# More, earlier filler matmuls behind the channel GEMM, and the dropped rows shared by three engines, in a fused RWKV and mixture-of-experts kernel

## The chip, the cores and the metric

One core of a Trainium2 chip. The metric is the time of one execution on the device in microseconds (us). Five engines run their own queues in order and meet through semaphores: TensorE (PE in the profile), VectorE (DVE), ScalarE (ACT), GpSimd (POOL) and SyncE (SP, which only issues transfers here).

## The reference

The input x is 2 sequences of 2048 tokens with 128 channels. A time-mixing block, a channel-mixing block and an expert block follow each other:

```python
h = layer_norm(x, ln1_g, ln1_b); hp = shift(h)
k = (h * mix_k + hp * (1 - mix_k)) @ w_tk          # the same with mix_v, w_tv for v
r = sigmoid((h * mix_r + hp * (1 - mix_r)) @ w_tr)
x1 = x + r * wkv(time_decay, time_first, k, v)      # a recurrence over the tokens
h2 = layer_norm(x1, ln2_g, ln2_b); hp2 = shift(h2)
kk = square(relu((h2 * cmix_k + hp2 * (1 - cmix_k)) @ w_ck))      # 128 -> 512
x2 = x1 + sigmoid((h2 * cmix_r + hp2 * (1 - cmix_r)) @ w_cr) * (kk @ w_cv)
x3 = norm(x + x2)                                   # norm: no gain, no bias
gates = softmax(x3 @ wg); idx = argmax(gates)       # 8 experts, top 1
loc = rank of the token among those of its expert; kept if loc < 512
y = gate * (gelu(x3 @ w1[idx] + b1[idx]) @ w2[idx] + b2[idx]) if kept else 0
out = norm(x3 + y)
```

All is float32. A token that is over its expert's capacity of 512 is dropped: its output is norm(x3).

## The kernel before

The 4096 tokens are worked in eight chunks of 512 (four tiles of 128), chunks 0 to 3 for the first sequence and 4 to 7 for the second. The recurrence is done with hardware scans along the tokens. Each chunk runs through some forty steps on four engines. The order of the steps on each engine is written out by hand in `ORDER` (L59): a list of `step:chunk` for each engine, which `run` (L315) turns into calls. Buffers are double, so a step of chunk c waits for the readers of chunk c - 2.

The steps that matter below:

- VectorE: `p2`, `zz`, `zs`, `zm` (sum of the blocks and statistics for the third norm), `x3` (the normed rows, L1012), `r0`, `r1`, `rc`, `ri`, `oh` (argmax and one-hot), `r2`, `r3`, `r4` (rank, gate and slot; the slot's index `sidx` at L1073), `wl` (residual of w1), `xd` (x + x1).
- TensorE: `cv` (the second channel GEMM), `x3` (transposes, L1170), `lg` (logits, L1267), `oh` (ranks by a triangular matrix, L1279 to L1283), `hot` (filler, L1291) and `keep` (filler, L1297).
- ScalarE: `x3` (copy of the transposed rows), `r1` (exponentials), `wh` (w1 rounded).
- GpSimd: `zm` (rstd by a power, L412), `xx` (x + x1 for chunks 0 to 3, L462), `r4` (scatter of the rows to `disp` in DRAM, one indirect transfer for each tile, L481).

The last chunk is cut into two halves from the third norm on, so the router works in nine groups, 0 to 8; groups 7 and 8 have two tiles each.

After its list, TensorE runs `WARM` wide filler matmuls (L1304) and then the experts: `expand` transposes an expert's 512 rows, `first` is the first GEMM as three float32r products of rounded parts and residuals, `second` the second. `expand(e)` waits for `e_in[e]`, the load of the expert's rows from `disp`, which SyncE issues (L370) when all nine groups are scattered. A float32 matmul of filler is two instructions in the trace.

Dropped rows need no expert. Their output is the normed row scaled once more (`drop_scale` on VectorE computes the scale `dsc`, and the scaling of a chunk is four instructions). Every row is scaled and written by SyncE (L377, semaphore `dout`); the rows of kept tokens are written over afterwards by indirect transfers from GpSimd (`send`, L502), of which the first waits until all eight transfers of `dout` have landed. ScalarE scales chunks 0 to 5 (L679) and VectorE chunks 6 and 7 (L1152). SyncE takes the chunks in order.

After the router's list GpSimd computes some rstd of the experts' norm (`RSTD_ON`) and sends.

Of the kernel before, what the change touches and what calls it, by code (L numbers as in the profile page):

```python
# [1390 lines left out]
```

## Time and profile before

| | us |
|---|---|
| median of three executions | 256.48 |
| lowest and highest | 253.59, 258.11 |
| the profiled execution, its own time | 257.06 |
| its span, first to last instruction | 255.3 |
| TensorE busy | 226.3 (89%) |
| VectorE busy | 199.1 (78%) |
| ScalarE busy | 173.5 (68%) |
| GpSimd busy | 154.4 (60%) |
| mean granted TensorE clock | 0.952 of 2.4 GHz |

Busy time is the sum over the instructions of an engine; a matmul counts until its modelled end, so neighbours overlap and the start-to-start time is the better price for one of a row. Positions are us from the span's start.

### The profile page before, as it was taken

What the parts mean: (1) busy time and instruction counts of PE and PEld (TensorE: products, weight loads), DVE (VectorE), ACT (ScalarE), POOL (GpSimd) and SP (SyncE); (2) the same over time, 40 slices, a digit from 0 to 9 for tenths busy, and PEclk for the clock granted to TensorE, in tenths of its full rate; (3) what the DMA queues carried; (4) which work ended last, traced back from release to release, by engine and by line L of the source; (5) the groups of instructions that cost most, each with busy time, mean ns of one, the idle gap of its engine ahead of it and who ended that gap; (6) DMA issues with size and microseconds to landing.
All of it is one profiled execution on the core that took longest, in us unless ns stands there. A gap on an engine that the chain in (4) does not pass through costs nothing. (4 is left out here: it accounts for less than half of the span.)

```text
span 255.3 us, 4450 instructions
## 1 busy us (share of the span) xinstructions
PE 226.3 (89%) x1351; PEld 173.8 (68%) x1351; DVE 199.1 (78%) x708; ACT 173.5 (68%) x303; POOL 154.4 (60%) x206
## 2 busy tenths in 40 slices
PE   5989999999999899999989998789999999998400
PEld 5838547486459666868685867778499999987400
DVE  3889999999999999999996898464217776778710
ACT  2169998999979998999778963127455577558200
POOL 4399589889962051774877887653001675776670
PEclk9999999999999999999999999759999999999855
DMA  6970000000000000010199611003980010110110
GB/s 197 310 284 3 1 0 0 4 1 0 0 0 3 0 0 4 10 33 3 40 328 334 167 43 33 14 19 95 325 266 4 20 48 29 38 35 28 37 51 6
DMA packets 20455, 17.94 MB, mean 70 GB/s; under 512 B 2290, under 2 KB 16135, under 8 KB 20432
## 3 DMA queue, kind: packets, MB, share of 16 engines
q1 hardware_dynamic: 18240, 13.97, 18.4%
q0 software_dynamic: 2048, 3.67, 4.4%
q8 instruction: 11, 0.18, 0.3%
q14 instruction: 12, 0.10, 0.1%
q10 hardware_dynamic: 144, 0.02, 0.1%
HBM read 9.76 MB, written 8.45 MB: 71 GB/s over the span
## 5 line engine op out<-in xcount | busy, mean ns | idle before, releaser
L481 POOL DMA_INDIRECT disp<-rows,sidx x32 | 35.1, 1097 | 12.7 <-issue 8.8
L411 POOL TENSOR_SCALAR lnw<-mv 128x4 f32<-128x4 f32 (+1 forms) x29 | 11.2, 387 | 47.1 <-DVE mv L738 46.0
L412 POOL TENSOR_TENSOR rs<-lnw,mhalf 128x4 f32<-128x4 f32 (+1 forms) x29 | 33.5, 1154 | 2.4
L1251 PE MATMUL ps_cv<-wcv_sb,kk 128*128 128x128 f32 x256 | 30.4, 276 | 0.3 <-DVE z L977 0.2
L1227 PE MATMUL ps_h<-cx,wck_sb 128*128 128x512 f32 x64 | 30.5, 600 | 0.2 <-DVE cx L932 0.2
L1251 PEld LDWEIGHTS ps_cv<-wcv_sb,kk 128*128 128x128 f32 x256 | 29.4, 192 | 1.3 <-issue 0.9
L502 POOL DMA_INDIRECT out_dram<-xn,tid x20 | 19.8, 990 | 8.4 <-issue 4.8
L707 ACT ACTIVATE kk<-ps_h,vcol 128x512 f32<-128x512 f32 x16 | 11.0, 688 | 20.2 <-PE ps_h L1345 20.1
L639 ACT ACTIVATE kk<-ps_h 128x512 f32<-128x512 f32 x32 | 17.7, 589 | 2.7 <-PE ps_h L1227 2.7
L430 POOL TENSOR_SCALAR xn<-x_raw,rs,nmr 128x128 f32<-128x128 f32 x28 | 18.1, 658 | 0.8
L642 ACT ACTIVATE kk<-kk 128x1024 f32<-128x1024 f32 x16 | 16.9, 1058 | 0.5
L1227 PEld LDWEIGHTS ps_h<-cx,wck_sb 128*128 128x128 f32 x64 | 11.0, 190 | 9.0 <-issue 6.7
L1175 PE MATMUL ps_vr<-hT,wm_sb 128*128 128x512 f32 x32 | 16.5, 598 | 0.0
L1176 PE MATMUL ps_vr<-hT,wm_sb 128*128 128x512 f32 x32 | 16.3, 592 | 0.0
L502 POOL DMA_INDIRECT out_dram<-x2n,tid x12 | 12.0, 996 | 5.1 <-DVE x2n L1142 2.5
L732 DVE BATCH_NORM_STATS2 st<-z 128x6 f32<-128x128 f32 x64 | 14.2, 280 | 0.4
L1319 PEld LDWEIGHTS ps_cv<-w_sb,kk 128*128 128x128 f32 x112 | 13.0, 192 | 0.8 <-ACT kk L707 0.5
L422 POOL TENSOR_SCALAR nmr<-mv 128x4 f32<-128x4 f32 x15 | 6.4, 425 | 11.9 <-DVE mv L738 11.6
L1319 PE MATMUL ps_cv<-w_sb,kk 128*128 128x128 f32 x112 | 13.2, 276 | 0.1
L541 ACT ACTIVATE hT<-ps_ta,vcol 128x512 f32<-128x512 f32 x8 | 6.1, 768 | 10.5 <-PE ps_ta L1170 10.5
L1319 PEld LDWEIGHTS ps_cr<-w_sb,kk 128*128 128x128 f32 x112 | 13.0, 192 | 0.3
L1319 PE MATMUL ps_cr<-w_sb,kk 128*128 128x128 f32 x112 | 13.1, 275 | 0.0
(198 smaller groups left out, 639.0 us busy)
## 6 DMA issues: line engine op xcount, KB each, us to landing
disp<-fill SPq DMA_DIRECT2D x8, 260.0 KB, 4.8
x_raw<-disp SPq DMA_DIRECT2D x8, 260.0 KB, 4.3
x_raw<-in_x_dram SPq DMA_DIRECT2D x8, 256.0 KB, 5.1
w_sb<-in_w_dram SPq DMA_DIRECT2D x8, 256.0 KB, 6.5
out_dram<-rows SPq DMA_DIRECT2D x8, 256.0 KB, 5.6
EF<-in_w_dram SPq DMA_DIRECT2D x4, 256.0 KB, 3.9
AB<-in_w_dram SPq DMA_DIRECT2D x4, 256.0 KB, 6.0
disp<-rows,sidx POOLq DMA_INDIRECT x32, 2.5
```

Of the source, the lines that this page charges most:

```text
L412: last = g.tensor_tensor(dst, w, mhalf[:, 0:w.shape[1]], ALU.pow)
L430: last = g.tensor_scalar(dst(j), src(j), rs[:, k, p, j:j + 1], nmr[:, k, p, 1, j:j + 1], ALU.mult, ALU.add)
L481: g.indirect_dma_start(out=disp[:, :], out_offset=bass.IndirectOffsetOnAxis(ap=sidx[q % 2][:, j:j + 1], axis=0), in_=rows[:, qt[q] + j, :] ...
L502: g.indirect_dma_start(out=out_rows, out_offset=bass.IndirectOffsetOnAxis(ap=tid[:, e, j0 + j:j0 + j + 1], axis=0), in_=eo[u % NEO][:, j, ...
L639: a.activation(kk[p][:, f, 0:ntok[c]], ps_h[f % 2][:, 0:ntok[c]], ACT.Relu).then_inc(s("relu"), 1)
L642: a.activation(both, both, ACT.Square).then_inc(s("kka"), 1)
L732: last = v.bn_stats(st[k][i % 2][:, j, :], src(j))
L1175: t_.matmul(dst[:, 0:ntok[c]], wm_sb[:, r, 0, :], hT[c % 2][:, 1:ntok[c] + 1], start=True, stop=False)
L1176: t_.matmul(dst[:, 0:ntok[c]], wm_sb[:, r, 1, :], hT[c % 2][:, 0:ntok[c]], start=False, stop=True)\
L1227: t_.matmul(ps_h[f % 2][:, 0:ntok[c]], wck_sb[:, f * P:(f + 1) * P], cx[c % 2][:, 0:ntok[c]], start=True, stop=True).then_inc(s("hmm"), 1)
L1251: last = t_.matmul(ps_cv[:, j * C:(j + 1) * C], kk[c % 2][:, f, (j0 + j) * TILE:(j0 + j + 1) * TILE], wcv_sb[:, f, :], start=(f == 0), sto ...
L1319: last = t_.matmul(e_bank(u)[:, j * C:(j + 1) * C], kk[p][:, f, t], w2_sb[:, e, f, :], start=(f == 0), stop=(f == FB - 1))
```

## The change

- `KEEP` becomes sixteen groups of four filler matmuls, from nine groups of four; `WARM` becomes 5, from 7.
- `DROP_ON = "PPPPAADD"`: GpSimd scales the dropped rows of chunks 0 to 3, behind its last scatter, ScalarE those of 4 and 5, VectorE those of 6 and 7. SyncE waits for each chunk by the semaphore of its engine.
- The orders of all four engines are new. The same steps stand in them, apart from the seven more `keep`.

```diff
-DROP_ON_DVE = 2
+DROP_ON = "PPPPAADD"
-KEEP = [4, 4, 4, 4, 4, 4, 4, 4, 4]
-WARM = 7
+KEEP = [4] * 16
+WARM = 5
 ORDER = dict(
...
-    r3:4 r4:4 wl:2 xd:6 ck:7 wl:3 p2:6 r0:5 r1:5 rc:5 ri:5 oh:5 zz:6 zs:6 zm:6 r2:5 xd:7 r3:5 r4:5 wl:4
-    x3:6 wl:5 p2:7 zz:7 wl:6 zs:7 wl:7 p2:8 zm:7 zz:8 r0:6 r1:6 rc:6 zs:8 ri:6 zm:8 oh:6 x3:7 r2:6 r3:6
-    r4:6 x3:8 r0:7 r1:7 r0:8 x2d:5 x2d:6 rc:7 r1:8 ri:7 oh:7 r2:7 r3:7 rc:8 r4:7 ri:8 oh:8 n1:7 r2:8
-    x2d:7 r3:8 r4:8""",
+    wl:1 r2:4 wl:2 r3:4 wl:3 r4:4 ck:7 wl:4 p2:6 r0:5 x2d:7 r1:5 rc:5 ri:5 oh:5 n1:6 zz:6 zs:6 zm:6 wl:5
+    r2:5 r3:5 r4:5 x3:6 wl:6 p2:7 xd:7 zz:7 wl:7 zs:7 n1:7 p2:8 zm:7 zz:8 r0:6 r1:6 zs:8 rc:6 zm:8 x3:7
+    ri:6 oh:6 r2:6 r3:6 r4:6 x3:8 r0:7 r1:7 rc:7 ri:7 oh:7 r0:8 r1:8 r2:7 rc:8 ri:8 r3:7 oh:8 r4:7 r2:8
+    r3:8 r4:8""",
...
-    x3:6 cv:8 lg:6 oh:6 keep:0 x3:7 lg:7 x3:8 keep:1 lg:8 keep:2 oh:7 oh:8 keep:3 keep:4 keep:5 keep:6
-    keep:7 keep:8""",
+    x3:6 cv:8 lg:6 keep:0 keep:1 x3:7 oh:6 keep:2 keep:3 x3:8 lg:7 keep:4 lg:8 oh:7 keep:5 keep:6 keep:7
+    keep:8 oh:8 keep:9 keep:10 keep:11 keep:12 keep:13 keep:14 keep:15""",
...
-    x2a:6 wh:0 x1m:6 r1:3 wh:1 x3:4 kk1:6 kk2:6 cr:6 x2a:7 x3a:3 wh:2 wh:3 r1:4 wh:4 wh:5 x1m:7 x3:5
-    r1:5 kk1:7 x3a:4 kk2:7 wh:6 cr:7 wh:7 x3a:5 x3a:6 x3a:7 x3a:8 x3:6 r1:6 x3:7 x3:8 r1:7 r1:8""",
+    x2a:6 x3a:3 x1m:6 wh:0 x3:4 r1:3 kk1:6 kk2:6 cr:6 x2a:7 wh:1 wh:2 r1:4 wh:3 x1m:7 x3:5 wh:4 wh:5
+    wh:6 wh:7 r1:5 x3a:4 kk1:7 kk2:7 cr:7 x3a:5 x3:6 x3a:6 r1:6 x3a:7 x3:7 x3:8 x3a:8 r1:7 r1:8""",
...
@@ sync
-                if c < NCH - DROP_ON_DVE:
-                    sp.wait_ge(s("drop"), c + 1)
-                else:
-                    sp.wait_ge(s("dropv"), c + 1 - (NCH - DROP_ON_DVE))
+                sp.wait_ge(*drop_done(c))
...
@@ gpsimd, behind run("pool", ...)
+            for c in range(NCH):
+                if DROP_ON[c] != "P":
+                    continue
+                pool.wait_ge(s("dsc"), 1)
+                for q in runs[c]:
+                    pool.wait_ge(scat[q], 16 * qn[q])
+                for k in range(t0[c], t0[c] + nt[c]):
+                    last = g.tensor_scalar(rows[:, k, 0:C], rows[:, k, 0:C], dsc[:, 2, k:k + 1], 0.0, ALU.mult, ALU.add)
+                last.then_inc(drop_by["P"], 1)
...
@@ scalar
-            for c in range(NCH - DROP_ON_DVE):
-                drop_rows(c)
+            for c in range(NCH):
+                if DROP_ON[c] == "A":
+                    drop_rows(c)
```

The steps `x2d`, `x3a`, and `xx`, `xd`, `n1` of chunks that another engine has, are empty in both kernels.

## Rows read from the trace of the kernel before

**Rows 1.** The page: granted TensorE clock in 40 slices of 6.4 us, in tenths.

```profile
PEclk9999999999999999999999999759999999999855
```

**Rows 2.** Busy time by stage: length, PE, PEld, DVE, ACT, POOL, granted clock, DMA share, GB/s.

```profile
20.00:130.00 110.00, 106.69 (x587) 73.05 (x587) 108.49 (x306) 101.82 (x173) 73.36 (x96) 1.00 0.04 12
130.00:158.00 28.00, 26.86 (x197) 21.83 (x197) 23.99 (x103) 20.36 (x38) 22.48 (x25) 1.00 0.61 180
158.00:162.50 4.50, 2.47 (x25) 2.15 (x24) 4.07 (x26) 0.61 (x2) 2.10 (x5) 1.00 0.03 12
162.50:172.40 9.90, 8.65 (x45) 8.50 (x46) 4.68 (x37) 2.19 (x5) 5.90 (x6) 0.50 0.07 21
...
182.50:238.00 55.50, 54.28 (x378) 48.73 (x377) 36.68 (x144) 33.54 (x50) 28.91 (x32) 1.00 0.23 71
```

**Rows 3.** TensorE in order of time, 157 to 183: start, length, line, out<-in, [idle before].

```profile
157.89 0.96 PE L1267 MATMUL ps_cr<-wg_sb,x3T 128*128 128x8 f32 x8
160.40 0.19 PE L1279 MATMUL ps_cr<-oh,tri 128*128 128x32 bf16 x1 [1.55 <-DVE oh L1045]
...
163.60 1.92 PE L1297 MATMUL ps_h<-ident 128*128 128x128 f32 x8
165.31 0.86 PE L1267 MATMUL ps_k<-wg_sb,x3T 128*128 128x8 f32 x4
...
169.39 0.19 PE L1279 MATMUL ps_k<-oh,tri 128*128 128x16 bf16 x1 [1.25 <-DVE oh L1045]
...
169.49 7.15 PE L1297 MATMUL ps_h<-ident 128*128 128x128 f32 x48
176.48 6.17 PE L1304 MATMUL ps_h<-wck_sb,ident 128*128 128x512 f32 x14
182.49 0.60 PE L1170 MATMUL ps_ta<-ident,x_raw 128*128 128x128 f32 x4
```

**Rows 4.** SyncE's transfers; the first load's time from issue to landing; landings of the rows.

```profile
176.09 3.80 SPq L370 DMA_DIRECT2D x_raw<-disp  x8
179.93 7.21 SPq L377 DMA_DIRECT2D out_dram<-rows  x8
...
x_raw<-disp SPq DMA_DIRECT2D x1, 260.0 KB, 2.6
...
DMA to landing us min/median/max: 2.2/3.7/5.9
```

**Rows 5.** Filler early in the kernel at full clock, and what follows it.

```profile
19.48 3.51 PE L1291 MATMUL ps_h<-ident 128*128 128x128 f32 x30
22.82 0.60 PE L1170 MATMUL ps_ta<-ident,xn 128*128 128x128 f32 x4
```

**Rows 6.** VectorE: the rows of group 7, and the last index.

```profile
160.27 0.60 DVE L1012 TENSOR_SCALAR rows<-z,mv,rs 128x128 f32<-128x128 f32 x2
...
170.37 0.16 DVE L1073 SCALAR_TENSOR_TENSOR sidx<-slot,pen 128x2 uint32<-128x2 f32 x1
```

**Rows 7.** GpSimd in order of time, from the scatter of group 7.

```profile
169.88 0.97 POOL L481 DMA_INDIRECT disp<-rows,sidx  x1 [2.34 <-DVE sidx L1073]
...
173.69 0.97 POOL L481 DMA_INDIRECT disp<-rows,sidx  x1 [0.30 <-issue]
...
198.47 1.06 POOL L502 DMA_INDIRECT out_dram<-xn,tid  x1 [2.06 <-DVE xn L1142]
```

**Rows 8.** The scalings, and GpSimd's scale of one tile (duration ns min/median/max).

```profile
173.64 7.12 ACT L679 ACTIVATE rows<-rows,dsc 128x128 f32<-128x128 f32 x24 [5.28 <-DVE dsc L958]
...
L430 POOL TENSOR_SCALAR xn<-x_raw,rs,nmr x28: 447/457/2018, 12.6 to 70.4; 128x128 f32<-128x128 f32 x28
```

**Rows 9.** VectorE beside GpSimd's add, and the next operation of its kind.

```profile
62.57 1.26 POOL L462 TENSOR_TENSOR x_raw<-x_raw,x 128x512 f32<-128x512 f32 x1
...
62.75 1.64 DVE L839 TENSOR_TENSOR LS<-LS,G 128x512 f32<-128x512 f32 x1
...
64.50 0.69 DVE L875 TENSOR_TENSOR Y<-Ax,V 128x512 f32<-128x512 f32 x1
```

More of the change, by code:

```diff
@@ new lines @@
+    dve="""ln1:0 ln1m:0 n1:0 ln1:1 ln1m:1 ln1:2 ln1:3 ln1m:2 m1:0 m2:0 m3:0 ln1m:3 ln1:4 s:0 m1:1 m2:1 d1:0
+    ln1:5 d2:0 ln1m:4 m3:1 bv:0 aa:0 s:1 df:0 yq:0 m1:2 yy:0 d1:1 ry:0 m2:2 d2:1 ln1m:5 x1:0 m3:2 x1s:0
+    x1m:0 ln1:6 s:2 m1:3 bv:1 m2:3 aa:1 m3:3 df:1 d1:2 yq:1 xd:0 n1:1 d2:2 ck:0 x2d:0 yy:1 ry:1 s:3 bv:2
+    aa:2 x1:1 x1s:1 df:2 x2d:1 x1m:1 yq:2 ln1m:6 yy:2 d1:3 m1:4 ry:2 m2:4 d2:3 ln1:7 p2:0 x1:2 n1:2 m3:4
+    x1s:2 ck:1 n1:3 x1m:2 n1:4 s:4 ln1m:7 bv:3 zz:0 aa:3 df:3 m1:5 zs:0 m2:5 d1:4 x2d:2 yq:3 m3:5 yy:3
@@ new lines @@
+    zm:0 m1:6 ry:3 d2:4 ck:2 m2:6 x1:3 m3:6 x3:0 bv:4 x1s:3 x1m:3 aa:4 df:4 s:5 yq:4 yy:4 p2:1 ry:4 d1:5
+    s:6 zz:1 r0:0 zs:1 r1:0 x1:4 rc:0 zm:1 ri:0 x1s:4 oh:0 d2:5 x1m:4 m1:7 ck:3 m2:7 bv:5 x3:1 r2:0 m3:7
+    x2d:3 d1:6 r3:0 p2:2 d2:6 xd:1 aa:5 df:5 zz:2 yq:5 yy:5 zs:2 r0:1 xd:2 ry:5 zm:2 r1:1 rc:1 s:7 ri:1
+    xd:3 bv:6 x2d:4 x1:5 x3:2 ck:4 aa:6 oh:1 x1s:5 r4:0 x1m:5 p2:3 r2:1 df:6 xd:4 yq:6 zz:3 yy:6 d1:7
+    ry:6 zs:3 r3:1 d2:7 r0:2 x1:6 r1:2 rc:2 zm:3 n1:5 x1s:6 ck:5 x1m:6 ri:2 r4:1 oh:2 x3:3 bv:7 p2:4
@@ new lines @@
+    r3:8 r4:8""",
+    pe="""ln1m:0 hot:0 kmm:0 vmm:0 ln1m:1 hot:1 kmm:1 rmm:0 hot:2 ln1m:2 vmm:1 hot:3 kmm:2 rmm:1 hot:4 hot:5
+    ln1m:3 ry:0 hot:6 vmm:2 kmm:3 rmm:2 hot:7 x1m:0 vmm:3 ln1m:4 cr:0 ck:0 ry:1 kk1:0 kmm:4 rmm:3 cv:0
+    ry:2 x1m:1 vmm:4 ln1m:5 cr:1 rmm:4 kmm:5 ln1m:6 ck:1 vmm:5 x1m:2 kmm:6 kk1:1 cr:2 ry:3 ck:2 ln1m:7
+    rmm:5 x3:0 cv:1 lg:0 kk1:2 kmm:7 x1m:3 ry:4 vmm:6 cv:2 oh:0 ck:3 cr:3 x3:1 kk1:3 rmm:6 lg:1 x1m:4
+    vmm:7 ry:5 cv:3 x3:2 ck:4 oh:1 kk1:4 cr:4 rmm:7 lg:2 x1m:5 ry:6 cv:4 ck:5 oh:2 x3:3 kk1:5 cr:5 lg:3
@@ new lines @@
+    ry:7 x1m:6 cv:5 x3:4 ck:6 oh:3 kk1:6 cr:6 lg:4 x3:5 x1m:7 oh:4 cv:6 lg:5 ck:7 oh:5 kk1:7 cr:7 cv:7
+    x3:6 cv:8 lg:6 keep:0 keep:1 x3:7 oh:6 keep:2 keep:3 x3:8 lg:7 keep:4 lg:8 oh:7 keep:5 keep:6 keep:7
+    keep:8 oh:8 keep:9 keep:10 keep:11 keep:12 keep:13 keep:14 keep:15""",
+    act="""ln1m:0 ln1m:1 m3:0 vmm:0 s:0 rmm:0 d2:0 m3:1 ln1m:2 vmm:1 s:1 x3a:0 rmm:1 d2:1 ln1m:3 m3:2 vmm:2 s:2
+    rmm:2 x1m:0 m3:3 ln1m:4 d2:2 x2a:0 x2a:1 vmm:3 kk1:0 kk2:0 s:3 rmm:3 cr:0 d2:3 x1m:1 m3:4 vmm:4
@@ new lines @@
+    ln1m:5 cr:1 s:4 x3a:1 rmm:4 ln1m:6 x2a:2 kk1:1 x1m:2 vmm:5 m3:5 kk2:1 d2:4 kk1:2 m3:6 x3:0 cr:2
+    x3a:2 ln1m:7 rmm:5 s:5 x2a:3 kk2:2 s:6 x1m:3 d2:5 r1:0 x2a:4 vmm:6 kk1:3 m3:7 x3:1 cr:3 kk2:3 rmm:6
+    d2:6 x1m:4 s:7 vmm:7 r1:1 x3:2 kk1:4 kk2:4 cr:4 x2a:5 x1m:5 d2:7 r1:2 rmm:7 kk1:5 x3:3 kk2:5 cr:5
+    x2a:6 x3a:3 x1m:6 wh:0 x3:4 r1:3 kk1:6 kk2:6 cr:6 x2a:7 wh:1 wh:2 r1:4 wh:3 x1m:7 x3:5 wh:4 wh:5
+    wh:6 wh:7 r1:5 x3a:4 kk1:7 kk2:7 cr:7 x3a:5 x3:6 x3a:6 r1:6 x3a:7 x3:7 x3:8 x3a:8 r1:7 r1:8""",
@@ L259, in rwkv_moe_kernel @@
             abin abexp th v_sb thr bv ascan df q y ry ryT x1 ln2_st ln2_mv x2nT h2T cx ck hmm relu crmm
-            thc cvmm p2 zz ln3_st ln3_mv drop x3T_mm x3T lgmm r0 r1 rexp rsum rgate rcand ridx oh rankmm
+            thc cvmm p2 zz ln3_st ln3_mv x3T_mm x3T lgmm r0 r1 rexp rsum rgate rcand ridx oh rankmm
             ohs rloc8 rloc rslot rsub sidx e_T e_x e_xlo e_w1hi e_w1lo e_h e_g e_y e_yb e_z e_st e_mv e_norm
-            e_tid newton dropv e_rstv e_sd e_rb efneg abneg""".split()
+            e_tid newton e_rstv e_sd e_rb efneg abneg""".split()
         for n_ in names:
@@ L271, in rwkv_moe_kernel @@
         x3_by = {e: sem(f"x3{e}") for e in sorted(set(X3_ON))}
+        drop_by = {e: sem(f"drop{e}") for e in sorted(set(DROP_ON))}
         scat = [sem(f"scat{q}") for q in range(NQ)]
@@ L325, in xx_done, with drop_done @@
             return xx_by[XX_ON[c]], XX_ON[:c + 1].count(XX_ON[c])
+        def drop_done(c):
+            return drop_by[DROP_ON[c]], DROP_ON[:c + 1].count(DROP_ON[c])
         def x2n_done(c):
@@ L679, in drop_rows @@
                     last = a.activation(rows[:, k, 0:C], rows[:, k, 0:C], ACT.Copy, scale=dsc[:, 2, k:k + 1])
-                last.then_inc(s("drop"), 1)
-            for c in range(NCH - DROP_ON_DVE):
-                drop_rows(c)
+                last.then_inc(drop_by["A"], 1)
+            for c in range(NCH):
+                if DROP_ON[c] == "A":
+                    drop_rows(c)
             def x_hi(e):
@@ L1146, in _ @@
             drop_scale()
-            for c in range(NCH - DROP_ON_DVE, NCH):
+            for c in range(NCH):
+                if DROP_ON[c] != "D":
+                    continue
                 dve.wait_ge(s("dsc"), 1)
@@ L1152, in _ @@
                     last = v.tensor_scalar(rows[:, k, 0:C], rows[:, k, 0:C], dsc[:, 2, k:k + 1], None, ALU.mult)
-                last.then_inc(s("dropv"), 1)
+                last.then_inc(drop_by["D"], 1)
             rest(0)
```

30 lines of the change are left out of this document (5 added, 25 removed).

## The prediction

> **What bounds the kernel now.** I read the views in this order: the strip of the page, a table of stages, then the instructions of each engine in the one stage where all engines are thin. In the strip of the granted clock the reader is to see one dip in slices 26 and 27, long before the last instructions [rows 1]. The stage table shows what stands around it. From 20 to 130 us VectorE is busy 108.49 of 110 us and TensorE 106.69; from 130 to 158 they are busy 23.99 and 26.86 of 28. From 182.5 to 238 TensorE is busy 54.28 of 55.5. Between them lie 24.5 us in which the router's last tiles are ranked, scattered and read back, and there the granted clock is 0.50 for 9.9 us, that is 1.2 GHz instead of 2.4 [rows 2].
>
> TensorE's own list shows what ends that stage. The logits of router group 6 begin at 157.89; then the engine waits 1.55 us for a one-hot, runs a little, and from 162.5 its clock is at the lower level. It comes back at 172.4, in the middle of 48 filler instructions. The filler and the 14 wide filler instructions (WARM) run without a pause up to the expert's first transpose at 182.49, and no wait is shown before that transpose [rows 3]. Was the data there? The first load of the dispatched rows is issued at 176.09 and landed 2.6 us later [rows 4], at 178.7. So the filler, not the data, sets the start of the experts: it is 3.8 us late. From 182.5 on TensorE is the bound to the end of its work, and the last sends on GpSimd follow from that. An earlier start of the experts moves the end by as much.
>
> **The change, part by part.**
>
> *Filler behind the last channel GEMM.* KEEP goes from 36 to 64 matmuls, each two instructions: 72 to 128. At the full clock 30 such instructions take 22.82 - 19.48 = 3.34 us, 0.111 each [rows 5]; at the half clock eight take 165.31 - 163.60 = 1.71 us, 0.214 each [rows 3]. WARM goes from 14 to 10 instructions of (182.49 - 176.48)/14 = 0.43 us [rows 3]: 4.3 us instead of 6.0, a gain of 1.7.
>
> What matters most is where the groups are put. Two of them now run at once behind lg:6, from about 158.7 (the eight logit matmuls of 157.89 take some 0.8 us), where the engine idled 1.55 us; they last 16 x 0.111 = 1.8 us, to 160.5. By then VectorE is almost ready with x3:7, which it now runs before ri:6 and oh:6. Before, it ran x3:7 at 160.27, behind oh:6 [rows 6]. So the hole in front of the fall of the clock is closed, the others are 0.2 to 0.3 us, and I take it that the clock stays at 2.4 GHz. Nothing in the trace shows what amount of work is enough. The nearest rows are the earlier stretches, of which 130 to 158 us was busy for 96% at 1.00, and the one before the fall, 158 to 162.5, with 2.47 of 4.5, 55% [rows 2]. With 1.8 us more it is 95%.
>
> *The sum on TensorE with the clock held*, from 158.7: 16 groups x 8 x 0.111 = 14.2 us; two pairs of transposes (0.3 each: four are 0.60), two sets of logits (half of the 0.86 at half clock) and three sets of ranks of 0.1 (169.39 to 169.49), 1.7 us together [rows 3]; WARM 4.3; waits for x3:7, oh:6, x3:8 and the like, 0.2 to 0.3 each, 0.8 (an estimate; bounds 0.3 and 2.0). That is 158.7 + 14.2 + 1.7 + 4.3 + 0.8 = 179.7, against 182.49: 2.8 us earlier.
>
> *Is the data there by 179.7?* The router's chain, step by step. oh:7 is ranked at about 165.2 (x3:8 turned at 163.3, logits 163.6, five dependent VectorE operations of 0.2). Four groups of filler (5 to 8) follow, 32 x 0.111 = 3.6 us, so the ranks of oh:8 stand at 169.0, though VectorE has had that one-hot ready since about 166.8. Before they stood at 169.39 [rows 3]. This filler costs the chain 2 us that it hides nowhere, yet the chain is not last. sidx:8 comes 1.0 us after the ranks (169.39 to 170.37 [rows 3, 6]), at 170.0. GpSimd scatters four times for group 6, twice for 7, twice for 8, 1.27 us apart. Before, it waited 2.34 us for sidx:7; now sidx:7 is there at 167.0. GpSimd was free of group 6 at 169.88 - 2.34 = 167.54; the 0.60 us of x3:7 ahead of oh:6 make that 168.1, and with 0.3 of issue the first of the pair starts at 168.4 instead of 169.88. The last two wait for sidx:8 until 170.9, so the last starts at 172.2 instead of 173.69 [rows 7]. SyncE's first load starts 2.4 us behind it (173.69 to 176.09), at 174.6, and lands at 177.2. The experts need it at 179.7: 2.5 us of slack. Filler stays what is late, and the gain is 2.8, not more. If filler were shorter by that slack, the data would be next.
>
> *Dropped rows.* ScalarE's 24 scalings (7.12 us from 173.64) become 8; GpSimd gets 16, VectorE keeps 8 [rows 8]. ScalarE's part was hidden: it ended at 180.8, under TensorE's filler, and its next operation waited for TensorE. Gain zero, but with the experts 2.8 us earlier the old split would have ended just when ScalarE is wanted, at about 180.3, so the new one keeps the way free. GpSimd's 16 stand behind its last scatter, from 173.2. The nearest rows, its per-partition scale of a 128x128 tile, have a median of 0.457 us and a maximum of 2.018 [rows 8]; I take the median, since VectorE, which could contend, is idle for most of 174 to 181. That is 7.3 us, to 180.5. Queued behind them on GpSimd are the first expert's rstd and the first send (198.47 before) [rows 7]. SyncE waits for chunk 0 first, so all eight output transfers stand behind GpSimd; but the loads of the dispatched rows are ahead of them in that queue and lose nothing. With chunk 3 at 180.5 the last four are issued 0.9 us apart (7.21/8), by 184.1, and land at the latest 5.9 us on, 190.0; the send wants them at 198.47 - 2.8 = 195.7 [rows 4, 7]. Cover: 5.7 us. Cost zero.
>
> *GpSimd beside VectorE.* While GpSimd ran its tensor_tensor at 62.57, VectorE's add took 1.64 us where the next of that kind takes 0.69 [rows 9]. The GpSimd scalings will do this to VectorE's eight scalings, of which nobody waits. The expert's first residual (xlo) starts at about 181, when they have ended; if they have not, it costs up to 0.5 us, one GpSimd scaling. The Trainium skill (GPSIMD Engine Reference, Key points) limits such contention to VectorE instructions in a 2-port mode or with two SBUF inputs; the residual reads one input from PSUM, so by that rule it pays nothing even then, and the sum would stay at 2.8.
>
> *New orders.* In the first 130 us VectorE has 1.5 us of idle time in 110, so an order of the same operations can win or lose little by waits: up to about 1 us there. The stretched operations are the other part. GpSimd's four adds (xx) stand at other places in its queue, and each may stretch a VectorE operation by 0.95 us or none: 3.8 us in all, of which the trace has some already. So the orders may give up to 3 or take as much. From 130 to 158 the queue of VectorE changes only in single pairs: xd:7 moves ahead into 155 to 158 in place of a residual of w1, and xd:6 goes earlier. ScalarE now does w1 rounds 6 and 7 ahead of kk1:7, four in a row; it has 7.6 us of idle time in these 28 [rows 2], and the steps for chunk 7 wait for TensorE there: cost 0 to 0.3. The moved xx and xd pass no DMA. I take zero for the orders, with -3 and +2.5 as ends.
>
> **Sum.** The profiled execution took 257.06 us, 1.8 more than its span of 255.3: 257.06 - 2.8 = 254.3. It is 0.6 above the median, 256.48, so the median becomes 253.7. The executions before spread from 253.59 to 258.11. With the clock held the old filler would end 3 to 4 us sooner (28 slow filler instructions at 0.103 less each, and the logits and the wait between them), so the fastest may be one in which it did not fall; then the change mainly makes the good case regular, and its own extra filler is what is left.
>
> **The rivals.**
>
> *The clock falls again.* For it: the trace shows how quickly it fell with 2 us of holes; waits of 0.2 to 0.3 remain. Each us at 1.2 GHz does about half the filler, so costs 0.48 us ((0.214 - 0.111)/0.214). From 2.8/0.48 = 5.8 us of low clock on the kernel is slower than before. With the old 9.9 us: four groups before oh:8 take 5.7 to 6.5 us instead of 3.6, and the end of filler comes at about 184, 1.5 us later than before: 258.0. If WARM too ran low, 4.3 more, 262. Against it: the hole at 158.85 is what the new groups fill.
>
> *The orders bring more.* The stretched operations vanish and the waits of 130 to 158 (4 us of VectorE) shrink: 3 us more, 250.7. For it: they are real idle time of a bound engine. Against it: TensorE is busy 26.86 of 28 us there, and would be late next.
>
> *The drop holds up the sends.* It decides when GpSimd needs over (195.7 - 5.9 - 3.6 - 173.2)/16 = 0.81 us for a scaling. At 2.018 it ends at 205.5 and the first send comes at 215; 32 sends, 1.27 us apart, and four rstd of 1.3 last 46 us more, to 261, and with a landing of 2.2 and the 1.8 outside the span the time is 265 or more. Against it: the median of 0.457.
>
> *The orders lose* what the filler gains: 256.5.
>
> **How the numbers follow.** Clock held, filler ends at 179.7: 0.55 (253.7, own range 252.2 to 255.3). Orders bring more: 0.17 (249.5 to 252.2). Clock falls again: 0.14 (256 to 262). Orders lose: 0.10 (255.3 to 257.5). Sends held up: 0.04. The range 250.4 to 258.4 leaves out about 2 in 10. Two per cent, 5.1 us, is what a measurement tells from no change: below 251.35 faster, above 261.6 slower. Faster 0.17, within 0.76, slower 0.07.
>
> **What would show it.** Right: granted clock 1.00 from 158 to 183; first TensorE transpose of x_raw at 179 to 180.5, without a wait before it; last scatter starting near 172; ScalarE's scalings 8 in 2.4 us; GpSimd's over before 183; first send no later than 196. Wrong: a stretch of 0.50; the first transpose waiting for a DMA; TensorE reaching lg:6 (157.89 before) more than 1 us earlier or later, which would be the orders; a send that follows a transfer of rows.

## The result: no faster, and by the ratio 0.9% slower

| | before | after |
|---|---|---|
| median (lowest to highest), 20 executions each | 256.62 (252.63 to 261.16) | 256.85 (255.96 to 259.46) |
| the profiled execution, its span, its mean clock | 257.06, 255.3, 0.952 | 257.86, 256.1, 0.968 |
| TensorE, VectorE, ScalarE, GpSimd busy | 226.3, 199.1, 173.5, 154.4 | 227.9, 199.8, 169.3, 163.7 |

The ratio of after to before is 1.0093, 95% interval 1.0065 to 1.0121. It is above the ratio of the medians because it leaves out executions more than 1.5% above the fastest of their kernel, and the kernel before has many of those. By the bound of 2% this is no change. The forecast was 253.7 us, a gain of 2.8: it does not hold. The tail, on which all of it rested, came out as forecast; the step that failed is the one on the new orders, which were taken at zero and cost 4.0 us in these two profiles.

Two views of the kernel after show both halves. The strip of the granted clock has its dip in slice 23 (141 to 147 us) and none at 162 [rows 1]:

```profile
PEclk9999999999999999999999799999999999999955
```

The stages, with the columns of [rows 2]; the second fence takes two of them apart:

```profile
20.00:130.00 110.00, 104.85 (x568) 71.18 (x566) 106.55 (x299) 100.64 (x170) 74.30 (x93) 1.00 0.02 7
130.00:158.00 28.00, 25.77 (x174) 20.82 (x175) 22.70 (x105) 20.89 (x40) 22.10 (x25) 0.94 0.68 193
158.00:162.50 4.50, 4.28 (x40) 4.07 (x38) 2.97 (x9) 0.81 (x2) 2.99 (x4) 1.00 0.11 37
162.50:172.40 9.90, 9.90 (x95) 9.74 (x95) 6.12 (x46) 2.88 (x7) 6.05 (x9) 1.00 0.06 19
```

```profile
140.00:144.00 4.00, 2.69 (x23) 2.43 (x22) 1.62 (x13) 3.97 (x9) 3.43 (x7) 1.00 1.16 314
144.00:148.00 4.00, 3.59 (x22) 3.53 (x23) 3.33 (x18) 3.15 (x8) 3.09 (x4) 0.57 0.61 150
```

VectorE, the bound of 20 to 130, is busy 1.94 us less in the same 110, with fewer instructions done: work that has moved to later. Then from 140 to 144 TensorE is busy 2.69 of 4 us, and from 144 to 148 its clock is 0.57. At 162 it is 1.00, where before it was 0.50. TensorE in order of time:

```profile
144.41 1.11 PE L1185 MATMUL ps_tb<-ident,rows 128*128 128x128 f32 x4 [0.99 <-DVE rows L1025]
...
161.89 0.96 PE L1282 MATMUL ps_cr<-wg_sb,x3T 128*128 128x8 f32 x8
162.70 2.03 PE L1312 MATMUL ps_h<-ident 128*128 128x128 f32 x16
...
172.64 6.50 PE L1312 MATMUL ps_h<-ident 128*128 128x128 f32 x56
178.97 4.46 PE L1319 MATMUL ps_h<-wck_sb,ident 128*128 128x512 f32 x10
183.27 0.60 PE L1185 MATMUL ps_ta<-ident,x_raw 128*128 128x128 f32 x4
```

From lg:6 to the expert's first transpose is 183.27 - 161.89 = 21.38 us; before it was 182.49 - 157.89 = 24.60 [rows 3]. The tail gained 3.22 us. But lg:6 itself stands at 161.89 instead of 157.89: the new orders in front of it cost 4.00. The balance is 0.78 us slower, and the span grew by 0.8.

The same two parts can be read off the other kernels. The table gives the start of five steps and of the first expert, from each kernel's trace (x1 and x3 on VectorE, lg:6 and the transpose on TensorE). From the first transpose to the last instruction it is 72.8 or 72.9 us in each of the first three, so what stands in front of it sets the end.

| kernel | x1:5 | x1:6 | x1:7 | x3:5 | lg:6 | first expert |
|---|---|---|---|---|---|---|
| before | 107.04 | 117.54 | 130.68 | 140.15 | 157.89 | 182.49 |
| after | 105.94 | 119.02 | 132.73 | 143.12 | 161.89 | 183.27 |
| old front, new tail | 106.01 | 116.50 | 129.64 | 139.11 | 156.86 | 178.24 |
| first scatter early | 106.08 | 118.10 | 131.12 | 141.51 | 158.80 | 180.18 |
| ry:6 first | 106.04 | 117.93 | 133.04 | 143.36 | 161.33 | 182.71 |
| both moved | 106.12 | 117.92 | 130.96 | 141.36 | 160.20 | 181.59 |
| row broken | 105.72 | 117.99 | 131.70 | 142.09 | 160.75 | 182.13 |
| zm:5 first too | 106.38 | 118.39 | 131.42 | 140.82 | 161.25 | 182.63 |

The row of before can't be read finer than about 1 us: the third kernel has its very front, and stands 1.03 or 1.04 earlier in each of the first five columns. Against the third, the kernel after loses 2.52 us by x1:6, 4.01 by x3:5 and 5.03 by lg:6.

Where, VectorE's idle times say. These are all its waits over 0.5 us in the kernel after between 100 and 160 us:

```profile
119.02 0.69 DVE L919 SCALAR_TENSOR_TENSOR x<-ps_tb,x_raw 128x512 f32<-128x512 f32 x1 [1.49 <-PE ps_tb L1185]
...
122.94 1.12 DVE L1025 TENSOR_SCALAR rows<-z,mv,rs 128x128 f32<-128x128 f32 x4 [0.62 <-POOL rs L414]
...
134.02 1.31 DVE L1025 TENSOR_SCALAR rows<-z,mv,rs 128x128 f32<-128x128 f32 x4 [0.51 <-POOL rs L414]
...
143.12 1.24 DVE L1025 TENSOR_SCALAR rows<-z,mv,rs 128x128 f32<-128x128 f32 x4 [2.38 <-POOL rs L414]
...
146.53 0.19 DVE L1064 TENSOR_TENSOR loc<-ps_cr,oh 128x32 f32<-128x32 f32 x1 [0.53 <-PE ps_cr L1298]
...
150.89 0.69 DVE L990 SCALAR_TENSOR_TENSOR z<-thc,ps_cv 128x512 f32<-128x512 f32 x1 [1.15 <-issue]
...
159.47 0.42 DVE L990 SCALAR_TENSOR_TENSOR z<-thc,ps_cv 128x256 f32<-128x256 f32 x1 [1.32 <-PE ps_cv L1266]
```

The kernel before waits 1.36 us at the fourth of these steps, 0.73 at the seventh, 0.58 at one that stands elsewhere (the ranks of group 3), and not at the others. Three of the seven name GpSimd. Its own list over 110 to 118 us:

```profile
110.93 0.19 POOL L424 TENSOR_SCALAR nmr<-mv 128x4 f32<-128x4 f32 x1 [4.79 <-DVE mv L751]
...
111.47 1.01 POOL L414 TENSOR_TENSOR rs<-lnw,mhalf 128x4 f32<-128x4 f32 x1
112.55 3.60 POOL L426 TENSOR_TENSOR nmr<-nmr,rs 128x4 f32<-128x4 f32 x1
116.33 1.22 POOL L483 DMA_INDIRECT disp<-rows,sidx  x1 [0.18 <-issue]
```

The same two steps in the kernel before, the first scatter and the product for `x1m:5`:

```profile
105.08 1.81 POOL L481 DMA_INDIRECT disp<-rows,sidx  x1 [0.28 <-issue]
...
113.99 1.81 POOL L424 TENSOR_TENSOR nmr<-nmr,rs 128x4 f32<-128x4 f32 x1
```

In the old order GpSimd scatters group 0 (`r4:0`) ahead of `x1m:5`, from 105.08, in time in which it has nothing else. In the new one `r4:0` stands behind `x1m:5` on GpSimd, and on VectorE its index comes at 110.29, behind `x1s:5`, instead of 103.95. So GpSimd idles 4.79 us, and the four scatters, 1.3 to 1.5 us apart, run from 116.33 in front of the statistics (`zm:3`, `x1m:6`) for which VectorE waits next.

The second thing is the product at 112.55, 128x4 elements. It lasts 3.60 us; the median of its line is 0.20, and in the kernel before the same product took 1.81. VectorE meanwhile runs seven operations with two inputs back to back:

```profile
111.80 0.68 DVE L888 TENSOR_TENSOR Y<-Ax,V 128x512 f32<-128x512 f32 x1
112.40 0.69 DVE L929 TENSOR_TENSOR x_raw<-x_raw,x 128x512 f32<-128x512 f32 x1
...
115.41 0.68 DVE L910 SCALAR_TENSOR_TENSOR Y<-THR,Y 128x512 f32<-128x512 f32 x1
116.02 0.86 DVE L745 BATCH_NORM_STATS2 st<-z 128x6 f32<-128x128 f32 x4
```

The product ends at 116.15, 0.06 after the last of the seven (115.41 + 0.68 = 116.09). ScalarE's x2n:5 waits for it, and behind that TensorE and x1:6.

### The profile page after: what moved, and what is told of

It reads as the page before. It is cut to its first block and busy times, and to the rows that moved or that the text cites. A ratio compares the mean times of both kernels' runs of the same rounds, so it can differ in the third digit from the quotient of the medians.

```text
span 256.1 us, 4554 instructions
## 1 busy us (share of the span) xinstructions
PE 227.9 (89%) x1403; PEld 176.6 (69%) x1403; DVE 199.8 (78%) x708; ACT 169.3 (66%) x287; POOL 163.7 (64%) x222
## 5 line engine op out<-in xcount | busy, mean ns | idle before, releaser
L1266 PEld LDWEIGHTS ps_cv<-wcv_sb,kk 128*128 128x128 f32 x256 | 30.1, 195 | 1.4 <-issue 1.4
L432 POOL TENSOR_SCALAR xn<-x_raw,rs,nmr 128x128 f32<-128x128 f32 x28 | 19.8, 717 | 0.8
L1312 PE MATMUL ps_h<-ident 128*128 128x128 f32 x128 | 15.4, 278 | 0.0
L1312 PEld LDWEIGHTS ps_h<-ident 128*128 128x128 f32 x128 | 14.7, 192 | 0.0
L1255 PE MATMUL ps_cr<-wm_sb,h2T 128*128 128x128 f32 x64 | 12.6, 278 | 1.0 <-DVE loc L1064 1.0
## 6 DMA issues: line engine op xcount, KB each, us to landing
x_raw<-in_x_dram SPq DMA_DIRECT2D x8, 256.0 KB, 5.2
w_sb<-in_w_dram SPq DMA_DIRECT2D x8, 256.0 KB
out_dram<-rows SPq DMA_DIRECT2D x8, 256.0 KB, 5.5
EF<-in_w_dram SPq DMA_DIRECT2D x4, 256.0 KB, 5.0
AB<-in_w_dram SPq DMA_DIRECT2D x4, 256.0 KB, 5.7
```

The lines of the kernel that those rows point to most:

```text
L432: last = g.tensor_scalar(dst(j), src(j), rs[:, k, p, j:j + 1], nmr[:, k, p, 1, j:j + 1], ALU.mult, ALU.add)
L1266: last = t_.matmul(ps_cv[:, j * C:(j + 1) * C], kk[c % 2][:, f, (j0 + j) * TILE:(j0 + j + 1) * TILE], wcv_sb[:, f, :], start=(f == 0), sto ...
L1312: t_.matmul(ps_h[0][:, 0:P], ident[:, :], ident[:, :], start=True, stop=True)
```

## The experiments

All are of the kernel after, or of the first of them, with the edit shown. Ratios are to the kernel before, whose median was 256.08, 256.01 and 257.31 us beside the three groups of kernels. (One of the 19 executions behind the last took 347.67 us at a mean clock of 0.65; without it the median is 256.88.) A time without other words is a median of ten executions, with the lowest and highest behind it; "New front, old tail", "WARM 1", "Nine groups" and "oh:6 ahead" have four.

### The two halves apart

**Old front, new tail.** The orders of before up to `lg:6` and `r1:6`, everything of the change behind them; sixteen groups, WARM 5 and the shared dropped rows stay.

```diff
-(all four queues: the new orders)
+(all four queues: the orders of the kernel before up to lg:6 on PE and r1:6 on DVE)
 (dve) ... zs:8 rc:6 zm:8 x3:7 ri:6 oh:6 ...
 (pe)  ... lg:6 keep:0 keep:1 x3:7 oh:6 ...
```

> The orders of before up to lg:6 on TensorE and rc:6 on VectorE; behind that the new order, sixteen groups of filler, WARM 5 and the new share of dropped rows. Theory 1 (the tail gains, the orders in front of it lose): lg:6 starts at 157.9 as before and the first transpose of x_raw 21.4 us later as in the changed kernel, at 179.3; the span is 252.1 and the time 253.9, 3.2 us under the profiled execution of before. Theory 2 (the longer filler costs what it brings, and the orders are innocent): at or above the kernel before, 256.5 to 257.5. Theory 3 (the scalings on GpSimd hold something up): a first send later than 196.

Measured: 252.79 us (252.64 to 253.86), ratio 0.9931 (0.9890 to 0.9972). lg:6 at 156.86, first expert 21.38 us later, as in the kernel after to the last digit; the clock is 1.00 from 158 to 180:

```profile
156.86 0.96 PE L1282 MATMUL ps_cr<-wg_sb,x3T 128*128 128x8 f32 x8
157.67 2.03 PE L1312 MATMUL ps_h<-ident 128*128 128x128 f32 x16
...
178.24 0.60 PE L1185 MATMUL ps_ta<-ident,x_raw 128*128 128x128 f32 x4
```

The tail of the change by itself takes the median 3.3 us down, 0.9 us below the forecast. By the ratio it is 1.8 us (0.7%). The executions of before spread over 6 us, these over 1.2. The mean granted clock of each execution tells where the gain lies: the three lowest of before, 252.45 to 252.70 us, had 0.973 or 0.974, those at 256.0 to 256.1 had 0.952. Here all ten have 0.972 to 0.978. The tail takes nothing off the best executions of before; it takes away the others.

**New front, old tail.** The other half: nine groups at their old places, WARM 7, ScalarE's scalings.

```diff
-DROP_ON = "PPPPAADD"; KEEP = [4] * 16; WARM = 5
+DROP_ON = "AAAAAADD"; KEEP = [4] * 9;  WARM = 7
 (orders: new up to lg:6 and r1:6, behind them as before)
```

> The new orders up to lg:6 and the tail of before: nine groups of filler at their old places, WARM 7, ScalarE scales chunks 0 to 5. Theory 1: lg:6 starts at 161.9 and the experts 24.6 us later, at 186.5, if the clock falls in the tail as before; span 259.3, time 261, 1.6% above before. Where the clock happens to hold in the tail 3 us less, 258. Theory 2: 255 to 257.

Measured: 260.34 us (259.93 to 261.32), ratio 1.0258 (1.0171 to 1.0344). lg:6 at 160.87, first expert at 185.47, 24.60 later, and the old hole is back. The clock was low here at an earlier place too, 0.72 from 130 to 136:

```profile
160.87 0.96 PE L1282 MATMUL ps_cr<-wg_sb,x3T 128*128 128x8 f32 x8
163.38 0.19 PE L1294 MATMUL ps_cr<-oh,tri 128*128 128x32 bf16 x1 [1.55 <-DVE oh L1058]
```

So each half moves the time the way it was said to: -3.3 and +4.3 us against the medians beside them, which add up to +1.0, while the change measured +0.2. By the ratios, 0.9931 and 1.0258, whose product is 1.019 against 1.009 measured, they add up no better. The directions are clear, the sizes are good to about 1 us (by the medians) or 2.5 (by the ratios).

### Where the new orders lose

**ry:6 first.** The longest new wait is x1:6 on its transposes (1.49). On TensorE they stand behind x1m:5, which waits for the stretched product.

```diff
-    (pe) ... rmm:7 lg:2 x1m:5 ry:6 cv:4 ...
+    (pe) ... rmm:7 ry:6 lg:2 x1m:5 cv:4 ...
```

> The changed kernel with one step moved on TensorE: the transposes ry:6 ahead of lg:2 and x1m:5, as before. If the wait of VectorE's x1:6 for them (1.49 us) is a cause, x1:6 starts at 117.6 instead of 119.0, lg:6 at 160.4 to 160.9 and the time is 1.0 to 1.5 us under the changed kernel, 256.4. If the loss only shows there and stands elsewhere (GpSimd late with its scatters), lg:6 stays within 0.4 of 161.9, because x3:3 to x3:5 then wait for GpSimd by as much more.

Measured: 257.08 us (256.12 to 259.15), ratio 1.0119 (1.0068 to 1.0169). x1:6 came at 117.93 without a wait, and two steps later x3:3 waited for GpSimd instead:

```profile
123.26 1.12 DVE L1025 TENSOR_SCALAR rows<-z,mv,rs 128x128 f32<-128x128 f32 x4 [1.68 <-POOL rs L414]
```

1.1 us won, 1.06 lost. The longest new wait was not the cause of the loss: behind it GpSimd was late anyway. The start of lg:6, 0.56 earlier, does not price the move, since the clock fell at another place: it was 0.72 from 130 to 136 and 1.00 from 140 to 148.

**First scatter early.** `r4:0` where its data is ready, on both engines.

```diff
-    (dve) ... d1:6 r3:0 p2:2 ... x1s:5 r4:0 x1m:5 ...
+    (dve) ... d1:6 r3:0 r4:0 p2:2 ... x1s:5 x1m:5 ...
-    (pool) ... zm:2 x1m:5 r4:0 xx:6 ...
+    (pool) ... zm:2 r4:0 x1m:5 xx:6 ...
```

> The changed kernel with r4:0 right behind r3:0 on VectorE and ahead of x1m:5 on GpSimd, so that the first four scatters run in GpSimd's idle time from about 97 instead of at 116.3. If the pile of scatters makes rs late for x3:3, x3:4 and x3:5 (0.62, 0.51 and 2.38 us of waits), these waits shrink to 0, 0 and about 1.4, TensorE's hole before 144.41 closes, its clock does not fall to 1.2 GHz at 144.5, and lg:6 starts 2 to 2.5 us earlier, near 159.6. If GpSimd's scatters are not the cause, lg:6 stays at 161.9.

Measured: 255.51 us (254.43 to 256.44), ratio 1.0071 (1.0025 to 1.0116); the executions lie in two clusters, 254.4 to 255.0 and 256.0 to 256.4. GpSimd scatters from 106.48, and the product takes 0.28 us. It begins inside the fifth of VectorE's seven and ends 0.06 us behind that one (114.34 + 0.68 = 115.02), while the last runs to 116.23. So here it was let in inside the row:

```profile
106.48 1.20 POOL L483 DMA_INDIRECT disp<-rows,sidx  x1 [0.20 <-issue]
...
114.80 0.28 POOL L426 TENSOR_TENSOR nmr<-nmr,rs 128x4 f32<-128x4 f32 x1
```

```profile
114.34 0.68 DVE L903 SCALAR_TENSOR_TENSOR Y<-Y,V 128x512 f32<-128x512 f32 x1
...
115.55 0.68 DVE L910 SCALAR_TENSOR_TENSOR Y<-THR,Y 128x512 f32<-128x512 f32 x1
```

lg:6 comes at 158.80, 3.09 earlier than in the kernel after. At x1:7 and at x3:5 it is 1.61 earlier; the other 1.48 arises behind x3:5, where the clock stayed at 1.00 in this profile. By the medians the edit gives back 1.3 of the 4.1 us (255.51, against 256.85 and 252.79). What did not go as expected: the scatters start at 106.48 and not near 97, x3:5 still waited 2.39 us for GpSimd, and x3:4 0.51.

**Both moved.** The two edits above together.

> The changed kernel with both single moves of the first four runs: scatter 0 early and ry:6 ahead of lg:2 and x1m:5. Alone the first gave 1.3 us and the second nothing. If they are two causes in a row (the second hidden while GpSimd was late), together they give 1.8 to 2.5: 254.4 to 255.0. If the second never mattered, 255.5.

Measured: 256.06 us (254.44 to 258.89), ratio 1.0054 (1.0009 to 1.0100), in the same two clusters. x1:6 without a wait, x3:5 waits 2.39 as before: once GpSimd is early, the order on TensorE is worth 0.2 us at x1:6 and nothing at the end. In this profile the clock fell (0.62 from 144 to 148), and from x3:5 to lg:6 it took 18.84 us; with the first scatter early alone it took 17.29, at 1.00. The difference, 1.5 us, is about that between the clusters. The median, 256.06, is above both of the times expected, and the lower cluster stands where that of the early scatter does.

**zm:5 first.** On top of the early scatter, GpSimd's `zm:5`, for which x3:5 waits, ahead of `x1m:7`.

```diff
-    (pool) ... r4:2 x1m:7 zm:5 r4:3 ...
+    (pool) ... r4:2 zm:5 x1m:7 r4:3 ...
```

> The kernel scatter0_early with GpSimd's zm:5 ahead of x1m:7. VectorE's wait of 2.39 us for x3:5 falls by the 2.0 us that x1m:7's four operations take, to about 1.0; TensorE's hole behind lg:4 closes and its clock holds there in every execution. Then its executions stand near the lower of the two levels of scatter0_early or under it: 253.5 to 254.7, without those at 256. If x1m:7 is as urgent, ScalarE's x2n:7 comes later and nothing is won: 254.5 to 256.

Measured: 257.11 us (255.81 to 258.19), ratio 1.0054 (1.0007 to 1.0101), above both ranges. The wait of x3:5 fell to 1.40, and others took its place:

```profile
140.82 1.12 DVE L1025 TENSOR_SCALAR rows<-z,mv,rs 128x128 f32<-128x128 f32 x4 [1.40 <-POOL rs L414]
...
144.83 0.69 DVE L953 TENSOR_TENSOR w1lo_sb<-EF,w1hi_sb 128x512 fp32r<-128x512 f32 x1 [1.58 <-ACT w1hi_sb L662]
```

x1m:7 is as urgent as zm:5. It leads to the last channel GEMM, and TensorE was busy only 1.91 of 4 us from 140 to 144; behind that its clock was 0.58 from 144 to 148.

**Row broken.** In the kernel after, one step of VectorE that reads a single input moved into its row of seven, with no other edit.

```diff
-    (dve) ... yq:6 zz:3 yy:6 d1:7 ry:6 zs:3 r3:1 ...
+    (dve) ... yq:6 zz:3 zs:3 yy:6 d1:7 ry:6 r3:1 ...
```

> The changed kernel with VectorE's four statistics zs:3 moved ahead of yy:6, d1:7 and ry:6, into the middle of seven operations in a row that read two tensors. GpSimd's product for x1m:5 lasts 3.60 us in the changed kernel and ends with that row. If the row keeps GpSimd from its memory, the product now ends in zs:3, at about 114.4, 1.7 us earlier, and x2n:5 on ScalarE starts near 114.6 to 115.9 instead of 116.19. If something else stretches it, it still ends at about 116.2. The time: ry:6 0.8 us later, x2n:5 earlier, 256.3 to 257.2.

Measured: 255.66 us (254.61 to 256.70), ratio 1.0056 (1.0008 to 1.0104), again two clusters (254.6 to 255.2, 256.2 to 256.7). The product ends at 114.12, just where zs:3 begins (114.11):

```profile
112.33 1.79 POOL L426 TENSOR_TENSOR nmr<-nmr,rs 128x4 f32<-128x4 f32 x1
114.31 1.21 POOL L483 DMA_INDIRECT disp<-rows,sidx  x1 [0.18 <-issue]
```

1.8 us less on GpSimd, and lg:6 comes 1.14 us earlier than in the kernel after, with the clock falling in both profiles (0.70 from 144 to 148 here). The edit ends the wait at the break, so it was the row of two-input operations that kept the product waiting here; the trace of the early scatter shows that such a row does not always do so. The median is 1.2 us below that of the kernel after and below the range expected, so the long wait is one of the causes of the loss. With the break it is 1.79 us, as in the kernel before (1.81).

### What the tail's gain is made of

These start from "old front, new tail" (252.79).

**Hole open.** The same sixteen groups, but the two behind lg:6 moved behind oh:8.

```diff
-    (pe) ... lg:6 keep:0 keep:1 x3:7 oh:6 keep:2 keep:3 ... oh:8 keep:9 ... keep:15
+    (pe) ... lg:6 x3:7 oh:6 keep:0 keep:1 ... oh:8 keep:7 keep:8 ... keep:15
```

> The kernel with the old orders in front and the new tail (252.8), with its two groups of filler behind lg:6 put behind oh:8 instead. The work is the same. If these two groups are what keeps the clock, it falls to 1.2 GHz some us behind lg:6 and TensorE's first transpose of x_raw comes 2 to 4 us later, at 180.5 to 182: 255 to 257, with executions near 253 where the clock happens to hold. If the clock holds without them, filler ends where it did or later by the hole, 178.2 to 179.5: 253 to 254.

Measured: 256.09 us (254.60 to 259.02), ratio 1.0008 (0.9959 to 1.0056).

```profile
156.00:160.00 4.00, 2.28 (x22) 2.19 (x20) 3.75 (x18) 0.23 (x1) 2.60 (x6) 1.00 0.08 26
160.00:164.00 4.00, 3.99 (x29) 3.87 (x29) 1.76 (x13) 0.38 (x1) 1.78 (x3) 0.71 0.00 0
164.00:168.00 4.00, 4.00 (x35) 4.00 (x35) 2.35 (x20) 2.06 (x4) 2.72 (x3) 0.87 0.12 38
```

A wait of 1.74 us for x3:7 stands before 160.01, and then the clock falls. The first expert comes 24.80 us behind lg:6. So the whole gain hung on these 16 instructions, but only in part by way of the clock. Four of the ten executions took 254.60 to 254.72 us at a mean clock of 0.975 or 0.976, where the forecast was near 253: with the clock most likely held, 1.9 us are still lost, about as much as the hole of 1.74 that nothing fills while the filler behind it stays as long. The fall of the clock is the rest, 1.4 to 2.1 us in five others (256.07 to 256.74, mean clock 0.968 to 0.971).

**Drops on ScalarE.** DROP_ON = "AAAAAADD", nothing else.

> The same kernel with ScalarE scaling chunks 0 to 5 as before and GpSimd none. ScalarE's 24 scalings then run from 172.1 to 179.2, and it is wanted for the first expert at 178.9: 0.3 us later at the experts' start, 252.8 to 253.4. If GpSimd's share is worth more than this, or costs something, it is more than 0.5 us off 252.8 on either side.

Measured: 252.87 us (252.73 to 253.26), ratio 0.9923 (0.9881 to 0.9965): the sharing of the dropped rows is worth 0.1 us. The expert's first matmul waits 0.43 us for ScalarE instead of 0.34.

**WARM 1.** WARM = 1 instead of 5.

> The same kernel with WARM 1 instead of 5: eight wide instructions of 0.43 us less, so filler ends 3.4 us earlier, at 174.8. The data is there later than that: first load issued at 173.3, landed at 175.9. If data is next behind filler, the first transpose starts at 175.9 with a wait for the transfer, 2.3 us earlier than 178.24, and the time is 250.5. If filler is not on the path (the rival), 252.8 stays. If the clock falls for want of filler, 252 or more.

Measured: 250.77 us (250.61 to 250.92), ratio 0.9820 (0.9727 to 0.9913).

```profile
174.10 1.02 PE L1319 MATMUL ps_h<-wck_sb,ident 128*128 128x512 f32 x2
176.31 0.63 PE L1185 MATMUL ps_ta<-ident,x_raw 128*128 128x128 f32 x4 [1.19 <-DMA x_raw<-disp]
```

Now the transfer is last. Filler had held the expert up by 178.24 - 176.31 = 1.9 us.

**Nine groups.** As few groups as before, WARM 7 as before, but placed by the hole: two behind lg:6, two before x3:8, one before lg:8, four behind oh:8, none between oh:7 and oh:8.

```diff
-KEEP = [4] * 16; WARM = 5
+KEEP = [4] * 9;  WARM = 7
-    (pe) ... lg:8 oh:7 keep:5 keep:6 keep:7 keep:8 oh:8 keep:9 ... keep:15
+    (pe) ... lg:8 oh:7 oh:8 keep:5 keep:6 keep:7 keep:8
```

> Old orders in front, the new tail on VectorE and the new places of filler, but nine groups and WARM 7 as before: two behind lg:6, two before x3:8, one before lg:8, none between oh:7 and oh:8, four behind oh:8. If the place of filler counts and not its amount, the clock holds, filler ends at 174.9 and data is next at about 176: 250.5 to 250.9, as with WARM 1. If the seven added groups are needed to hold the clock, it falls near 166 and the time is 252 to 255.

Measured: 250.93 us (250.50 to 250.99), ratio 0.9790 (0.9711 to 0.9870).

```profile
158.00:162.00 4.00, 4.00 (x40) 3.84 (x40) 3.23 (x22) 0.61 (x2) 1.69 (x5) 1.00 0.00 0
162.00:166.00 4.00, 2.63 (x30) 2.54 (x28) 2.72 (x25) 2.18 (x5) 3.09 (x4) 1.00 0.07 22
164.00:176.00 12.00, 9.92 (x49) 6.22 (x49) 7.41 (x45) 4.15 (x11) 9.84 (x18) 1.00 0.22 62
```

The expert waits 1.03 us for its rows at 176.30. A hole of 1.37 us stands at 165.35, and the clock held at 1.00 behind it. The amount of filler is that of the kernel before, so no more of it is needed for the gain. What differs from before is its place, the order of the tail on VectorE, and the sharing of the dropped rows (worth 0.1); place and order were not taken apart in this run, but the new order with the hole left open brought nothing (256.09). Its median is 6.4 us below the 257.31 beside it, and 5.9 below the 256.85 of the kernel after. All executions of this kernel and of WARM 1 (250.50 to 250.99) lie below the lowest of the kernels before (252.45) and after (255.96), so both are faster than either; with four executions each, the intervals of the ratios leave open whether it is by 2%.

**oh:6 ahead.** A try to take the index of group 6 earlier, and with it all scatters.

```diff
-    (dve) ... zm:8 x3:7 ri:6 oh:6 r2:6 ...          (pe) ... keep:1 x3:7 oh:6 ...
+    (dve) ... ri:6 zm:8 oh:6 x3:7 r2:6 ...          (pe) ... keep:1 oh:6 x3:7 ...
+KEEP = [4, 3] + [4] * 11; WARM = 3
```

Two groups of filler, not four, stand between oh:7 and oh:8.

> Aimed at the bound behind filler, the scatters: oh:6 ahead of x3:7 again on VectorE and TensorE, 51 matmuls of filler and WARM 3. sidx:6 comes 0.5 to 0.6 us earlier, so do all eight last scatters, which run without a gap, and the load: 250.1 to 250.4 against 250.8 with WARM 1 alone. If GpSimd's second rstd, not sidx:6, starts that row, nothing: 250.8.

Measured: 251.97 us (250.94 to 252.68), ratio 0.9823 (0.9740 to 0.9905). No gain over WARM 1. `r4:8` waited 2.31 us for a transfer of `disp` (its index buffer is the one that group 6's scatters read), so the scatters had a gap of 0.96 us. With less filler the wait grew and the clock was 0.80 from 176 to 180:

```profile
176.58 0.63 PE L1185 MATMUL ps_ta<-ident,x_raw 128*128 128x128 f32 x4 [2.32 <-DMA x_raw<-disp]
```

## Why the prediction was wrong, step by step

**The step that failed: "New orders."** It took zero, with -3 and +2.5 as ends; it was +4.0 in the profiles of before and after (+5.0 against the profile of "old front, new tail"), and +4.1 by the medians of after and "old front, new tail" (256.85 - 252.79). Both the value and the bound were wrong. The way of pricing was the fault: it asked how much idle time the bound engine has to lose by (1.5 us in 110) and how many GpSimd adds could stretch a VectorE operation. Neither limits a loss. A queue that is full can still be made to wait, by a late result of an engine that is itself half idle. The step spoke of the four adds and of the residuals of w1, and not of `r4:0`, although the diff moves it past `x1m:5` in GpSimd's queue and four scatters hang on it. They took GpSimd from 105.08 to 110.82 in the profile before; put behind x1m:5 they fill 116.33 to 121.38, when `zm:3` is due. It also looked at the contention from one side only: VectorE's operation stretched by GpSimd's [rows 9]. Here it was GpSimd's that was held, by 3.4 us, of which 1.6 were there before. The rule drawn on, of the Trainium skill (GPSIMD Engine Reference, Key points), names VectorE instructions with two SBUF inputs, and the row of seven is of that kind; the trace of the kernel after agrees.

The text under what would show the forecast wrong named this reading, lg:6 more than 1 us off. It gave the case that the orders lose a chance of 0.10, with 255.3 to 257.5 us; the time was inside. It was inside the whole range of 250.4 to 258.4 too, by the width of that range and not by its mechanism.

**The tail, right in its mechanism and its size.** Positions are compared after taking off the 4.0 us by which lg:6 is late.

| | forecast | measured, less 4.0 |
|---|---|---|
| granted clock behind lg:6 | 1.00 | 1.00 |
| gain from lg:6 to the first expert | 2.8 | 3.22 |
| first expert | 179.7 | 179.3 |
| last scatter | 172.2 | 172.0 |
| SyncE's first load | 174.6 | 174.3 |
| slack of the data | 2.5 | 1.9 (WARM 1) |
| GpSimd's 16 scalings | 7.3 | 5.74 |
| first send | 195.7 | 195.2 |

The lines behind the last five, of SyncE, GpSimd and ScalarE in the kernel after:

```profile
178.30 3.83 SPq L375 DMA_DIRECT2D x_raw<-disp  x8
```

```profile
176.04 0.97 POOL L483 DMA_INDIRECT disp<-rows,sidx  x1 [0.30 <-issue]
177.05 5.74 POOL L497 TENSOR_SCALAR rows<-rows,dsc 128x128 f32<-128x128 f32 x16
...
199.22 1.07 POOL L514 DMA_INDIRECT out_dram<-xn,tid  x1 [2.06 <-DVE xn L1155]
```

```profile
176.97 2.45 ACT L691 ACTIVATE rows<-rows,dsc 128x128 f32<-128x128 f32 x8 [5.81 <-DVE dsc L971]
```

The last scatter came right by another way. The forecast let the last pair wait for sidx:8; in the kernel after sidx:8 is written at 173.52, 1.2 us ahead of the pair (174.75), and the scatters in a row without a gap set the end.

"Gain zero" for the dropped rows was right (0.1). The scalings cost 0.36 us each beside a quiet VectorE, less than the median of 0.457 that was taken; nothing hung on it. The send's idle time before it is 2.06 us as it was [rows 7], so the rows did not hold it up.

**The guess on the spread.** That the fastest executions of the kernel before are those in which the clock did not fall, and that the change makes this case regular, fits: with the old front and the new tail the ten executions lie within 1.2 us, beside a lowest of 252.45 for the kernel before. The mean clocks bear it out: 0.952 in the profile, where 9.9 us at 0.50 take 0.019 off the mean, so about 0.971 without the fall (an estimate), and 0.971 to 0.974 in the executions of before at 252.5 to 253.7 us. None of these was profiled, so where their clock was low is not shown.

**The rivals.** The clock did fall again, in other places, ahead of the tail. Of the seven profiles with the new orders in front, four have it low behind the holes at 141 to 144, two (ry:6 first; new front, old tail) from 130 to 136, and one, the first scatter early, nowhere before the end. The two clusters of that kernel are about 1.5 us apart. A fall at these places was not among the cases. The chance given to the orders' loss (0.10) was too low for an edit of some hundred moved steps on four engines, priced by no single one of them.

**What stays open.** With the first scatter early, the front is still 1.9 us behind the old one in the profiles, and 2.7 by the medians (255.51 against 252.79). The waits at x1:6 (0.44), x3:4 (0.51) and x3:5 (2.39 instead of 1.36) hold about that much, but no run took them away without opening others. Why two profiles of the same front differ by 1 us (before and "old front, new tail") is open too, and so is what lets GpSimd's product in between two operations of a row in one trace and not in the others.

## What to carry to other kernels

Price a new order by each step that passes another on a second engine: when its input is ready, what that engine does in the gap it leaves, and who is due when it runs instead. The idle time of the bound engine is no limit on what an order can cost. When filler is there to hold a clock, put it into the first hole and then take away until the data is late; here nine groups, in places chosen by the holes, did more than sixteen.
